# The weighted gathered rows of the graph layers, moved from VectorE to ScalarE

**Profiler page.** One profiled execution on the slowest core, in us unless ns is written; L12 is line 12 of the kernel. 1 busy time (PEld: TensorE's weight loads), 2 busy tenths in 40 slices (PEclk: granted clock), 3 DMA queues, 4 the chain that ended last, 5 costly groups with the idle time before them and its releaser, 6 DMA issues.

```text
span 3693.5 us, 39844 instructions
## 1 busy us (share of the span) xinstructions
PE 1560.5 (42%) x9427; PEld 1305.6 (35%) x9427; DVE 2072.2 (56%) x3800; ACT 1109.0 (30%) x2390; POOL 2601.9 (70%) x2458
## 2 busy tenths in 40 slices
PE   3666654545534666666355554555111111111110
PEld 3565554544433555554234433334111001011010
DVE  6887757778784665665455555556434233233241
ACT  3666653444432333333233332333000000000000
POOL 7777777777747777883777555530777777777776
PEclk9999986666657888888677777777555555555555
DMA  5777744444434666665555555553222112112120
GB/s 154 226 213 216 215 148 134 142 141 141 142 113 155 213 203 216 222 204 174 158 169 166 155 154 163 163 158 110 71 66 65 51 51 66 51 50 66 52 60 18
DMA packets 267802, 502.09 MB, mean 136 GB/s; under 512 B 62487, under 2 KB 69645, under 8 KB 267694
## 3 DMA queue, kind: packets, MB, share of 16 engines
q1 hardware_dynamic: 192110, 426.15, 34.2%
q0 software_dynamic: 75584, 74.78, 9.6%
HBM read 270.54 MB, written 232.82 MB: 136 GB/s over the span
## 4 chain that ended last, share of the span: by engine, by line
POOL 24%; DVE 15%; issue 14%; DMA 11%; PE 3%; SPq 2%; ACT 1%; POOLq 0%; DVEq 0%; ACTq 0%
POOL GX L590 12%; POOL out_rows L634 12%; DMA out_rows<-X 8%; DVE SS L1530 3%; DMA tab_dram<-DA 2%; DVE B L1527 2%; DVE UU L1546 2%; DVE UU L1544 2%; DVE X L1519 1%; DVE Y L1549 1%; PE ps L873 1%; PE ps L869 1%; SPq L341 1%; ACT TS L1074 1%; DVE DH L1496 1%
## 5 line engine op out<-in xcount | busy, mean ns | idle before, releaser
L590 POOL DMA_INDIRECT GX<-tab_dram,ix x1176 | 1286.2, 1094 | 479.8 <-issue 347.1
L718 PE MATMUL ps<-ident,PR 128*128 128x128 f32 x980 | 192.5, 357 | 1117.3 <-DVE PR L1537 843.3
L718 PEld LDWEIGHTS ps<-ident,PR 128*128 128x128 f32 x980 | 156.5, 186 | 1167.1 <-DVE PR L1537 704.4
L634 POOL DMA_INDIRECT out_rows<-G,ix x392 | 465.3, 1187 | 119.1 <-issue 118.8
L590 POOL DMA_INDIRECT G<-in_x,ix x392 | 432.4, 1103 | 118.0 <-issue 117.2
L590 POOL DMA_INDIRECT GX<-in_x,ix x392 | 380.6, 971 | 118.1 <-issue 115.1
L1526 DVE COPY B<-SS 128x64 f32<-128x64 f32 x84 | 19.4, 230 | 655.4 <-DMA GX<-tab_dram,ix 655.4
L1110 ACT ACTIVATE TS<-ps 128x896 f32<-128x896 f32 x84 | 76.2, 908 | 855.9 <-PE ps L718 855.9
L895 PE MATMUL ps<-center,TS 128*128 128x128 f32 (+1 forms) x782 | 148.0, 349 | 307.5 <-DVE X L1514 302.5
L895 PEld LDWEIGHTS ps<-center,TS 128*128 128x128 f32 (+1 forms) x782 | 131.9, 255 | 324.8 <-issue 304.6
L1514 DVE TENSOR_TENSOR X<-ps,DA 128x512 f32<-128x512 f32 x98 | 67.6, 690 | 317.1 <-DMA out_rows<-X 316.3
(11 more groups left out here) (276 smaller groups left out, 4591.2 us busy)
## 6 DMA issues: line engine op xcount, KB each, us to landing
tab_dram<-DA SPq DMA_DIRECT2D x291, 256.0 KB
G<-tab_dram SPq DMA_DIRECT2D x194, 256.0 KB
tab_dram<-Y SPq DMA_DIRECT2D x84, 448.0 KB, 2.6
IN<-tab_dram SPq DMA_DIRECT2D x84, 448.0 KB, 5.0
pre_dram<-PR SPq DMA_DIRECT2D x84, 448.0 KB, 5.5
IN<-srcT_dram SPq DMA_DIRECT2D x98, 256.0 KB
G<-in_x SPq DMA_DIRECT2D x97, 256.0 KB
DA<-tab_dram SPq DMA_DIRECT2D x97, 256.0 KB
```

What stands on the lines that cost most here:

```text
L590: nc.gpsimd.indirect_dma_start(out=buf[:, b, t, :], out_offset=None, in_=table, in_offset=bass.IndirectOffsetOnAxis(ap=ix[:, b, t:t + 1], ...
L634: nc.gpsimd.indirect_dma_start(out=out, out_offset=bass.IndirectOffsetOnAxis(ap=ix2[:, b, t:t + 1], axis=0), in_=OB[:, b, t, :], in_offset ...
L718: last = tr(dst_ps[:, q * P:q * P + np_], rows_sb[0:np_, 2 * q:2 * q + 2, :].rearrange("p t f -> p (t f)"), ident[0:np_, 0:np_])
```

**Old kernel.**

| | before |
|---|---|
| time, median of 3 (lowest to highest) | 3689.92 us (3688.47 to 3694.74) |
| profiled execution: its own time / its span | 3695.36 us / 3693.5 us |
| PE busy | 1560.5 us (42%) |
| DVE busy | 2072.2 us (56%) |
| ACT busy | 1109.0 us (30%) |
| POOL busy | 2601.9 us (70%) |
| granted TensorE clock, mean | 0.708 |
| stretch of convolution 0 (1137 to 1713 us): DVE / ACT / POOL busy | 354.18 / 201.09 / 448.09 us |
| stretch of convolution 1 (1713 to 2570 us): DVE / ACT / POOL busy | 470.41 / 261.72 / 455.23 us |
| stretch of convolution 2 (2570 to 3693 us): DVE / ACT / POOL busy | 391.37 / 86.00 / 859.48 us |

**Task.**

```python
def _gcn_conv(x, W, b, row, col, ew, n):
    xw = x @ W
    deg = jax.ops.segment_sum(ew, col, num_segments=n)
    dis = jnp.where(deg > 0, jax.lax.rsqrt(deg), 0.0)
    norm = dis[row] * ew * dis[col]
    msg = xw[row] * norm[:, None]
    out = jax.ops.segment_sum(msg, col, num_segments=n)
    return out + b
h = _gcn_conv(h, W0, b0, row, col, ew, n)
for W, b in ((W1, b1), (W2, b2)):
    h = jax.nn.relu(h)
    h = _gcn_conv(h, W, b, row, col, ew, n)
```

**Change tried.** The one multiplication of a chunk on VectorE is replaced by 14 ScalarE instructions, one for each slot, each with the slot's edge weights as its scale per partition. They stand behind the PSUM copy and the flags in ScalarE's order; VectorE's scan waits for the last of them.

```diff
+                def weighted(k, b, j):
+                    at = CH * l + k
+                    act.wait_ge(l_ld[b], (j + (1 + (l + 1) * NB4)) * 16 * C)
+                    if not (isinstance(k, int) and at < 1):
+                        act.wait_ge(S["l_scan"], at)
+                    for t in range(C):
+                        last = fn(B[:, 0:D, 1 + t], GX[:, b, t, :], ACT.Copy, scale=ew[:, bass.ds(k * C + t, 1)])
+                    last.then_inc(S["l_gfree"], 1)
+
                 flags(0, 0)
                 flags(1, 1)
+                weighted(0, 0, 0)
                 def gcn_four(j):
                     for b in range(R4):
...
                         gcn(k, b % 2, l == 2 and not (known and k == 0), more=not known or k + 2 < CH)
+                        if not known or k + 1 < CH:
+                            weighted(k + 1, (b + 1) % R4, j + (1 if b == R4 - 1 else 0))
...
             for l in range(3):
                 def sums(k, b, j):
                     b2, half, cs, at = b % 2, j * 2 + b // 2, bass.ds(k * C, C), CH * l + k
-                    dve.wait_ge(l_ld[b], (j + (1 + (l + 1) * NB4)) * 16 * C)
-                    v.tensor_copy(B[:, 0:D, 0], SS[:, 1 - b2, 0:D, C])
-                    tt(B[:, 0:D, 1:C1].rearrange("p f t -> p t f"), GX[:, b], repeat(ew[:, cs], D), ALU.mult).then_inc(S["l_gfree"], 1)
+                    do(v.tensor_copy(B[:, 0:D, 0], SS[:, 1 - b2, 0:D, C]))
                     dve.wait_ge(S["l_gfree"], at + 1)
                     dve.wait_ge(S["l_as"], at + 1)
...
-                each = (R4, R4 + TURN, 4 * R4)[l]
+                each = (2 * R4, 2 * R4 + TURN, 5 * R4)[l]
```

**Outcome.** Change in run time: +5.7%.

| | before | after |
|---|---|---|
| time, median | 3691.44 us (4 runs) | 3901.32 us (4 runs) |
| ratio, 95% interval | | 1.0567, 1.0549 to 1.0586 |
| span of the profiled execution | 3693.5 us | 3897.4 us |
| first scan of convolution 0 / last | 1139.40 / 1723.81 us | 1142.46 / 1841.74 us |
| first scan of convolution 1 / last | 1784.29 / 2548.89 us | 1904.74 / 2758.09 us |

The kernel became 5.7% slower, 210 us; the two profiled executions are 203.9 us apart. The start of each chunk's scan, read from the timelines of both kernels, shows where. After is 3.1 us late at the first chunk of convolution 0, 117.9 us at its last one, 209.2 us at the last one of convolution 1, and 206.4 us at the last one of convolution 2. So convolution 0 lost 115 us between its first and its last chunk, convolution 1 about 89 us (120.5 to 209.2), and convolution 2 nothing.

The account below looks back on a forecast made before the run. VectorE's order of work was taken to bound convolutions 0 and 1, GpSimd convolution 2. Scan delays of 120 and 81 us, about 200 us, less a sixth left 165 us: 3855 us, between 3790 and 3930 us.

Parts of the forecast that it names:

- VectorE's order sets the pace of convolutions 0 and 1: Convolutions 0 and 1: product, scan, sum and three row operations on VectorE come before the next blocks and their stores.
- the copies begin when the flags are done: ScalarE's flags end at 1421.93 us (convolution 0) and 2266.05 us (convolution 1); the scans had started at 1420.72 and 2266.29 us.
- such a move: Copies run while VectorE waits for stores: 1.7 us off each of 56 chunks, 95 us, about 3595 us; chance of faster 0.03.
- 0.20 us per copy: ScalarE's copies: 0.14 to 0.26 us each, likeliest 0.20, so 2.8 us for 14, plus 0.3 us for start and signal.
- The later scan: Scan start per chunk: 4.3 us later in convolution 0, 2.9 us in convolution 1; over 28 chunks each, 120 and 81 us.
- A sixth off: Taken from about 200 us for chunks where late gathers or queued stores set the pace, leaving 165 us.
- Convolution 2 unchanged but for some us at the tail: Convolution 2: GpSimd bounds it and VectorE idles for most of a chunk, so only the tail grows, by a few us.

**Why the prediction was right, and by how much its terms were off.**

The measured 3901 us lie inside the range of 3790 to 3930 us, in its upper half, 46 us above the likeliest value of 3855 us. The main cause is the place of ScalarE's 14 copies: they begin when VectorE already stands before the scan, and the scan waits for all 3.49 us of them, in each chunk of convolutions 0 and 1. With the same copies earlier in ScalarE's order the kernel took 3649 us.

- **That VectorE's order sets the pace of convolutions 0 and 1, and the scan of each chunk would have to wait for ScalarE.** Right: with the same 14 copies in the same place but with no scan waiting for them, the kernel took 3701 us in place of 3901 us. In the timeline VectorE idles 6.18 and 4.82 us before the scan, up to 0.04 us after the last copy.
- **That the copies begin when the flags are done, which is about when the product used to be finished.** Right. The loss is one of place: with the copies moved to where ScalarE waited for VectorE's row operations, the kernel took 3649 us, 44 us less than before. The prediction priced such a move at 95 us; in convolution 1 it gave 1.73 us per chunk, but in convolution 0 only 0.88 us, where GpSimd's gathers run without a pause, and the starts of the two convolutions lost 27 us. That ScalarE has 30% busy time did not help, since its free time lies elsewhere in the chunk.
- **0.20 us per copy, and 3.1 us for the run with its start and signal.** Too small, by 0.3 us per chunk: from the end of the flags to the scan it was 3.42 us. Fourteen copies took 3.49 us, 0.24 us each; 0.09 us of each is the scale read from a tile, which the copies with a constant scale in the attention layer, from which the figure came, did not have. With half of the copies the kernel took 3796 us, 105 us less.
- **The later scan, 4.3 us in convolution 0 and 2.9 us in convolution 1, in all 120 and 81 us.** Measured: 4.63 and 3.42 us per chunk where the lag grows evenly, which over 28 chunks each would be 130 and 96 us, 225 in all. At the last scan of convolution 1 the lag was 209 us.
- **A sixth off, about 36 us, for chunks where gathers or stores set the pace.** Too large, and its reason held for few chunks. The measured shortfall against the even rates is 16 us (225 less 209), and 13 us of it lie in six chunks: the first four of convolution 0 lost 10.4 us in place of 18.5, and the first two of convolution 1 lost 2.3 us in place of 6.8. There VectorE had waited for gathers before the change too (3.86 and 3.87 us ahead of the second and third chunk of convolution 0, 6.08 us ahead of the second of convolution 1). In the later chunks nothing was shared: in convolution 0 they became 27.9 and 24.0 us long in turn from 23.3 and 19.6 us, and GpSimd, which had waited for no engine there, waited 78.2 us for the copies. A lengthened path is not shared with the engine that was nearly as late. Of the 46 us between the likeliest value and the measured time, some 24 come from the size of the delay per chunk (225 in place of 201) and some 20 from this discount; without it the forecast of about 200 us would have been near the measured 210 us, partly by luck, since its terms were too small and it left out the chunks that lose less.
- **Convolution 2 unchanged but for some us at the tail.** Right for the body: the lag stays between 206 and 212 us through its 28 chunks, as GpSimd's gathers and stores of rows pace it (72% of the chain of waits there before the change, the rest mostly the time between them). The tail did not add to it; the last lag is 206.4 us after 211.2 us at the start. With the copies that no scan waits for, this convolution ran 10.6 us shorter than before by the same reading, so such a difference tells nothing of the change.

The last chunk of convolution 2 shows what hides in that stretch (after):

```profile
3792.65 3.50 ACT L1111 ACTIVATE B<-GX,ew 128x64 f32<-128x64 f32 x14 [21.94 <-DMA GX<-tab_dram,ix]
...
3796.24 2.16 DVE L1540 TENSOR_TENSOR_SCAN SS<-AS,B 128x960 f32<-128x960 f32 x1 [23.98 <-issue]
```

ScalarE waited 21.94 us for the last gather, and VectorE 23.98 us for the copies; there the kernel before had VectorE wait 24.18 us for the same gather:

```profile
3587.98 0.22 DVE L1526 COPY B<-SS 128x64 f32<-128x64 f32 x1 [24.18 <-DMA GX<-tab_dram,ix]
```

Two things stay open. The added copies that nobody waits for cost 9 us (ratio 1.0025; up to 19 us in convolutions 0 and 1 by the timeline), and no run tells whether that is ScalarE's time in the blocks or the buffers that come free later. The 27 us that the kernel with the earlier copies loses at the starts of convolutions 0 and 1 were read from the timeline, and not tried by themselves.

**What to carry to other kernels.**

A unit of work that goes to an idle engine is worth what the receiving engine's program order allows: compare the time at which that engine reaches it with the time at which its reader stands ready, and not the busy shares. If the reader is ready first, all of the new run is added to each round, also where it is 3.5 us against 1.7 us of work saved; put in the stretch where the engine waits anyway, the same run can win, as far as the next bound allows (here GpSimd's gathers in convolution 0). When one operation becomes many small ones, price each by the distance between two of them with the same kinds of operands, a scale from a tile included.

**What was not expected of the hardware.**

- With four forms of the copy in turn, in the kernel where no scan waits for them, a scale from a tile made ScalarE's copy of 64 elements 0.239 us from one to the next in place of 0.147 us with a constant. A register in its address (3.50 us for 14, against 3.50 us with a fixed one) and a write to words 60 bytes apart (3.50 against 3.44 us) changed next to nothing.
- Convolution 0 was closer to GpSimd's limit than its busy time tells: before the change 444.01 of 574 us busy, but 111.2 us more in pieces of 0.3 us between one gather and the next, and no wait for another engine.
